# Attention loops written out, and each score matmul split over the four column strips of the array

### Which function is being tuned?

```python
q = ln(silu(xn) @ w_q + b_q, g_q, be_q) * 128 ** -0.5      # k likewise, v without the norm
w = softmax(einsum("bhid,bhjd->bhij", qh, kh), axis=-1)     # 8 heads of 16 features
o = einsum("bhij,bhjd->bhid", w, vh)
h = h + (silu(o) @ w_o + b_o)
```

### What was edited?

The loops over pairs of the attention stage on SyncE, TensorE, ScalarE and VectorE become Python loops, so that all four pairs are straight code with constants in the waits. And a score is no longer one matmul of 128 keys but four of 32 keys, each into its own 32 partitions of the same PSUM buffer; all four stream the same 512 queries, and the last one raises `scored`. The inputs, the buffers, the order of the steps and all waits stay.

```diff
@@ on SyncE
-                with sp.Fori(0, PAIRS - 1) as p:
-                    pair(p, False)
-                pair(PAIRS - 1, True)
+                for p in range(PAIRS):
+                    pair(p, p == PAIRS - 1)
@@ score, on TensorE
                         pe.wait_ge(score_free, p * PAIR * GH + 1 + max(unit - SRING + 1, 0))
-                        nc.tensor.matmul(psS[unit % SRING][:, :],
-                                         ks[buf][0:ROWS, GH * gb + hh, tile * P:(tile + 1) * P],
-                                         qs[buf][0:ROWS, half, GH * gb + hh, :],
-                                         start=True, stop=True).then_inc(scored, 1)
+                        for q in range(P // HP):
+                            last = nc.tensor.matmul(psS[unit % SRING][q * HP:(q + 1) * HP, :],
+                                                    ks[buf][0:ROWS, GH * gb + hh, tile * P + q * HP:tile * P + (q + 1) * HP],
+                                                    qs[buf][0:ROWS, half, GH * gb + hh, :], start=True, stop=True)
+                        last.then_inc(scored, 1)
@@ on TensorE (and likewise on VectorE)
-                with pe.Fori(0, PAIRS - 1) as p:
-                    pair(p, False)
-                pair(PAIRS - 1, True)
+                for p in range(PAIRS):
+                    pair(p, p == PAIRS - 1)
@@ on ScalarE
-                with act.Fori(0, PAIRS) as p:
+                for p in range(PAIRS):
                     pair(p)
```

More of the change, by code:

```diff
@@ L1107, in _ @@
                         turn_maxima(0, 0)
-                with dve.Fori(0, PAIRS - 1) as p:
-                    pair(p, False)
-                pair(PAIRS - 1, True)
+                for p in range(PAIRS):
+                    pair(p, p == PAIRS - 1)
 def load_outputs(sp, r, w, o_cols, inv_l, inputs):
```

### What does the profiler show before the change?

The page is one execution under the profiler, slowest core; times in us unless marked ns, Lnnn a source line. Parts: engine busy times, 40 slices in busy tenths (PEclk is TensorE's granted clock), DMA queues, the critical chain, the costliest instruction groups (busy, mean ns, idle before and its releaser), DMA issues. The chain is left out here.

```text
span 1252.4 us, 21560 instructions
## 1 busy us (share of the span) xinstructions
PE 1047.6 (84%) x6000; PEld 417.7 (33%) x6000; DVE 984.2 (79%) x2004; ACT 762.8 (61%) x1414; POOL 220.4 (18%) x321
## 2 busy tenths in 40 slices
PE   0576475448999989999989999989999958888888
PEld 0455364401222221222212222212222125848566
DVE  4689879778888877888868888868888348868785
ACT  1366567705777766777767777767777845141422
POOL 6785766320000000000000000000000001202020
PEclk9777585757999998999998999989999987988979
DMA  2234874991636453536463455553400231312111
GB/s 68 68 104 127 152 154 71 198 185 17 91 57 82 77 74 52 83 61 81 68 90 48 70 76 66 85 75 47 72 18 17 73 109 52 101 51 84 33 33 34
DMA packets 92064, 97.17 MB, mean 78 GB/s; under 512 B 26289, under 2 KB 64758, under 8 KB 91958
## 3 DMA queue, kind: packets, MB, share of 16 engines
q1 hardware_dynamic: 80950, 86.46, 37.2%
q0 software_dynamic: 2560, 5.25, 3.2%
q10 hardware_dynamic: 8448, 4.20, 1.1%
HBM read 61.36 MB, written 34.08 MB: 76 GB/s over the span
## 5 line engine op out<-in xcount | busy, mean ns | idle before, releaser
L1090 DVE TENSOR_REDUCE b_neg_max<-psM 128x1 f32<-128x1024 f32 x512 | 602.6, 1219 | 114.5 <-PE psM L996 114.5
L1065 ACT ACTIVATE prob<-psS 128x512 f32<-128x512 f32 x1024 | 529.8, 604 | 204.6 <-PE psS L1012 200.8
L1012 PE MATMUL psS<-qs,ks 99*128 99x512 bf16 x1024 | 323.5, 394 | 19.9 <-issue 9.5
L1026 PE MATMUL psO<-prob,vs 128*17 128x512 f32 x2048 | 273.1, 606 | 0.1
L994 PE MATMUL psM<-ks,qs 64*128 64x512 bf16 x512 | 207.2, 405 | 31.4 <-PEq L859 16.8
L996 PE MATMUL psM<-kd,qd 64*128 64x512 bf16 x512 | 207.2, 405 | 0.0
L1012 PEld LDWEIGHTS psS<-qs,ks 99*128 99x128 bf16 x1024 | 77.5, 97 | 337.8 <-ACT prob L1065 232.0
L891 POOL CAST mpart<-b_neg_max 128x16 bf16<-128x16 f32 x32 | 6.3, 196 | 681.1 <-DVE b_neg_max L1090 673.0
L994 PEld LDWEIGHTS psM<-ks,qs 64*128 64x128 bf16 x512 | 47.7, 93 | 212.6 <-issue 154.7
L326 POOL DMA_INDIRECT emb<-in_table,idx x80 | 79.4, 992 | 34.0 <-issue 18.3
L1287 ACT ACTIVATE y_t<-c_psT 128x512 f32<-128x512 f32 x16 | 9.6, 597 | 88.4 <-PE c_psT L1347 88.4
(11 more groups left out here) (132 smaller groups left out, 1135.9 us busy)
## 6 DMA issues: line engine op xcount, KB each, us to landing
qk_parts<-qk_part SPq DMA_DIRECT2D x48, 256.0 KB, 3.3
qs<-qk_parts SPq DMA_DIRECT2D x192, 64.0 KB, 4.2
ks<-qk_parts SPq DMA_DIRECT2D x96, 128.0 KB, 4.8
qd<-qk_parts SPq DMA_DIRECT2D x64, 128.0 KB, 4.8
o_cols<-ot SPq DMA_DIRECT2D x32, 256.0 KB, 5.5
qs<-mpart_t SPq DMA_DIRECT2D x384, 1.0 KB, 1.7
v_rows<-vrow SPq DMA_DIRECT2D x16, 272.0 KB, 13.3
vs<-v_rows SPq DMA_DIRECT2D x8, 544.0 KB, 7.3
```

The costliest lines, as they stand in the source:

```text
L1012: nc.tensor.matmul(psS[unit % SRING][:, :], ks[buf][0:ROWS, GH * gb + hh, tile * P:(tile + 1) * P], qs[buf][0:ROWS, half, GH * gb + hh, :] ...
L1026: last_mm = nc.tensor.matmul(psO[HP * hh:HP * hh + VW, :], vs[buf][:, tile, GH * gb + hh, :], prob[step % PRING][:, hh, :], start=tile == ...
L1065: nc.scalar.activation(prob[step % PRING][:, hh, :], psS[unit % SRING][:, :], ACT.Exp).then_inc(score_free, 1)
L1090: nc.vector.tensor_reduce(neg_max[e % 2][:, unit:unit + 1], psM[count % MRING][:, :, :], AX.XY, ALU.max, negate=True).then_inc(max_free, 1)
```

### What were the times without the change?

| | us |
|---|---|
| median of 3 runs (1250.18 to 1252.12) | 1250.78 |
| profiled execution, whole time | 1254.17 |
| its span, first to last instruction | 1252.4 |
| PE busy in the span | 1047.6 |
| DVE busy | 984.2 |
| ACT busy | 762.8 |
| POOL busy | 220.4 |
| attention stage, about | 258 to 1015 |

### What happened to the run time?

The edit saved 2.7% of the run time.

The changed kernel takes 1215.72 us (median of 4 runs, 1214.78 to 1217.78), the kernel before 1250.48 (1248.01 to 1252.12): a ratio of 0.9726, 95% interval 0.9705 to 0.9747. The forecast was 1213, range 1202 to 1236. The profiled execution of the changed kernel took 1214.78, its span 1213.0; the one of before took 1254.17.

What follows compares the result with a forecast made beforehand. TensorE was taken to set the pace. From the profiled 1254.2 us, 22.9 for the written-out loops and 14.8 for the strips were subtracted, giving 1216.5, as a median 1213, range 1202 to 1236.

Steps and rivals of the forecast that it cites:

- Part 1: Attention's pair loops written out as straight code: saves 22.9 us, lower bound 13.7.
- the pair ends: Three places where the pair loop ends and TensorE stops, then runs at a slow clock: 8.4 + 8.6 + 5.9 us lost.
- the straight code: Written-out loops on all engines cost a step nothing, since the last pair already ran straight code at the same pace.
- The head, 0.12: Idle array time between value products and a step's first score goes, as both now use 32-column strips: -0.12 us a step.
- Strips side by side: A score's four bf16 strips on TensorE run together, so a score still takes 0.22 us.
- the rival: Strips not side by side: each score takes 0.43 us, +215 us in all, 1428 us; chance 0.09.
- Loads: On TensorE, loading 32 bf16 columns of score weights takes 0.096 us, like 17 fp32 or 128 bf16 columns.
- the other bound: Slower loads of 32 columns, 0.013 us each, two in the open per step: 5.5 us, time 1218.
- Skew: Last of four strips trails by 0.02 us at score-to-maxima handovers; with the fourth score's wait, 0.05 a step lost.
- the wait for the exponential ahead of the fourth score: Fourth score needs its PSUM buffer back from ScalarE's first exponential; strips add up to 0.02 to 0.04 us a step.
- the upper bound of 25.4: Strips' saving over 212 steps if skew is wholly hidden, 0.12 us a step; central forecast 14.8.
- the copy-out steps: Each eighth step, where the output's copy-out delays exponentials and the fourth score: these 32 steps gain nothing from strips.

Runs made afterwards that it cites:

- Waits swapped: Changed kernel with ScalarE's first exponential's two waits in the other order, so the wait for the score sits on the exponential itself: 1205.62 us, ratio 0.9642.
- the other order: TensorE runs scores 0-2, value products, fourth score, both maxima pairs, against the waits-swapped kernel; with 14 steps of lead 1168.57 us with strips, 1198.40 with whole scores.

### Why was the prediction right, and which term was mis-sized?

**Part 1: the pair ends right, the straight code not.** The 22.9 of the ends came in full: 22.87 by the pitches, the pair's last step 3.53 (forecast near 3.5), the clock whole. But the loops written out alone gave 13.7 in all, since their straight code, which the prediction took to be free, cost 0.06 a step (below). Nor did it see that ScalarE's loop alone would have kept the ends as long; since the change takes out every loop, that did no harm.

**The head, 0.12: right.** 0.98 to 0.87, and the run with strips of 64 columns shows the cause to be the one named. **Strips side by side: right.** Two scores take 0.62, one 0.40: 0.22 a score, not the 0.43 of the rival. The Trainium skill, TensorE: Matmul & The Clock Gate, Measured speedup vs the span model, gives 2.38 times for three strips. Read as a rate that makes an estimate of 0.28 here; the trace has 0.22 and so no such shortfall. **Loads: right.** One load of 32 bf16 columns takes 93 ns in the median, one of 128 columns took 96, so the 5.5 of the other bound is not owed. By the line's view (ns min/median/max, first and last start):

```profile
L1012 PEld LDWEIGHTS psS<-qs,ks x4096: 92/93/116, 288.0 to 979.5; 99*32 99x32 bf16 x196
```
The rule of the Trainium skill, TensorEngine Tiling (Array Packing), Restrictions, that column tiling switches the fast load off costs nothing that these rows show.

**Skew: about right.** Waits swapped, the strips save 0.091 of the 0.116 that the head gives (0.986 to 0.870, medians of the records). By difference 0.025 go to skew and the last strip; the prediction took 0.05.

**The mis-sized term: straight code at nothing, and with it the wait for the exponential ahead of the fourth score.** The prediction priced that wait at 0.02 to 0.04 and saw only the strips' share in it. It named the chain rightly (the score, ScalarE's first exponential, 0.65 later the fourth score, no slack), but took the straight code to be free by the earlier trace rows: the last pair already had it at the same pace. ScalarE did not: its loop ran all four pairs. Writing it out put a wait instruction of 17 ns ahead of that exponential, 0.06 a step on a chain with no slack. So the plain step is 2.675 against 2.63, and the attention gained 9.5 beyond the pair ends, where 14.8 was forecast. Without that wait instruction it gains 21.9 beyond them (44.8 in all with the swap, less 22.9), near the upper bound of 25.4.

**What was left out on both sides.** The last 12 steps, which have no maxima pairs, gained 0.15 each, and the copy-out steps, put at nothing, 1.1 in all. And the shorter steps use up the lead of the maxima: a step of 3.59 at 504 us (the wait of 0.73 for the DMA shown above), and in the attention 8.7 us in 16 waits of TensorE's loads for these DMAs where before had 4.3 in 5. The steps ahead of a copy-out lost 0.5 by it where they should have gained.

**The sum.** It forecast 37.7 between the profiled executions; they differ by 39.4, but only 32.4 of it is the attention, and 7 is the last stage, at another clock. The medians differ by 34.8. That the forecast is only 2.7 off the median is in part luck: the wait instruction took 12.4 in the attention (44.8 less 32.4) that the prediction had not counted, and the rest gained 7.1 more than it had counted (44.8 less 37.7), by a smaller skew and in steps that it had put at nothing. The kernel that the prediction described, with straight code that is free, is the one with the waits swapped, and that took 1205.6.

**What stays open:** what a change of the array's division waits for; why ScalarE stands for 4 us behind its branch; and why the last stage has more or less time at 1.2 GHz from kernel to kernel. The three with ScalarE's attention loop have 239.4 to 240.0 in it, the ten others 231.7 to 236.9; whether that is the loop or chance, no run tells.

### What carries over to other kernels?

Before calling straight code free, look whether every engine already runs it somewhere in the trace; and where an instruction has two waits, order them so that the one that comes last sits on the instruction itself: here that is the wait written first. Count how often the matmul stream changes the array's division in a step: here each change cost some 0.1 us, and grouping the products by division (with one step more of lead) took the swapped kernel from 1205.6 to 1168.6 (1201.0 with the lead alone), about as much again as the whole change. A faster step eats the lead of everything that is fetched ahead; when a reorder makes the plain steps shorter and the time longer, look for the step that waits.

### What did the runs show that was not expected?

- A wait instruction of its own on ScalarE: 17 ns long, 0.061 us from its start to that of the exponential behind it, 0.06 a step.
- A loop's turn on ScalarE: its branch is recorded with 45 ns, but the engine then stands for 3.96 us, and the place costs 7.4 to 9.1 with the slow clock that follows (0.76 granted over the next ten microseconds).
- Changes of the array's division, waits swapped, by order and by whether scores are whole: five in a step 2.706, four 2.615, in the other order with whole scores (four) 2.60 in the mean, with strips (two) 2.50 with VectorE nearly full. The Trainium skill, TensorEngine Tiling (Array Packing), Key Properties, says that changing the tiling mode drains TensorE. The rows agree that each change costs, 0.09 to 0.13; that it is a drain, they can't show.
